# Attention: the second set of additions of halves moves from VectorE to GpSimd

### What is the reference?

```python
q = (query @ Wq + bq).reshape(n, b, H, D).transpose(1, 2, 0, 3)      # k and v in the same way
q, k = sigmoid(q), sigmoid(k)
sink_incoming     = 1.0 / (dot(q + EPS, k.sum(axis=2) + EPS) + EPS)
source_outgoing   = 1.0 / (dot(k + EPS, q.sum(axis=2) + EPS) + EPS)
conserved_sink    = dot(q + EPS, (k * source_outgoing[..., None]).sum(axis=2) + EPS) + EPS
conserved_source  = clip(dot(k + EPS, (q * sink_incoming[..., None]).sum(axis=2) + EPS) + EPS, -1, 1)
sink_allocation   = sigmoid(conserved_sink * (float(n) / float(hw)))
source_competition = softmax(conserved_source / temperature) * float(c)
kv  = einsum('bhsd,bhse->bhde', k, v * source_competition[..., None])
out = einsum('bhnd,bhde->bhne', q, kv) * sink_incoming[..., None] * sink_allocation[..., None]
out = out.reshape(b, n, c) @ Wo + bo
t = t + (query + out)
t = t + ffn(layer_norm(t))        # a product with the signs of the weights, clipped and rounded
```

### What does the change do?

GpSimd makes the first addition for odd n as well, with the same wait for the product, and VectorE's own is gone. The waits of all others stand as they were: VectorE's product for n still waits until the first addition of the same buffer is done, and `sumA` for those of both.

```diff
@@ VectorE, weigh(i, c)
                     tt(l2[:, n % 2, :], wb[n % 2][:, :], v[:, c, :], ALU.mult).then_inc(wb_free, 1)
-                    if n % 2:
-                        dve.wait_ge(wb_free, no + 1)
-                        need(dve, up_ready, no - 1)
-                        pr_ = prod[1]
-                        tt(half[1], pr_[:, 0:2, :], pr_[:, 2:4, :], ALU.add).then_inc(half_ready[1], 1)
@@ GpSimd, add_up(i, c)
                     hf = half[n % 2]
-                    if n % 2 == 0:
-                        pool.wait_ge(wb_free, no + 1)
-                        need(pool, up_ready, no - 1 if c or n else no)
-                        tt(hf, prod[0][:, 0:2, :], prod[0][:, 2:4, :], ALU.add).then_inc(half_ready[0], 1)
+                    pool.wait_ge(wb_free, no + 1)
+                    need(pool, up_ready, no - 1 if c or n else no)
+                    tt(hf, prod[n % 2][:, 0:2, :], prod[n % 2][:, 2:4, :], ALU.add).then_inc(half_ready[n % 2], 1)
                     pool.wait_ge(half_ready[n % 2], PAIR // 2 * i + NB // 2 * c + n // 2 + 1)
                     tt(up[:, c, n * W:(n + 1) * W], hf[:, 0, :], hf[:, 1, :], ALU.add).then_inc(up_ready, 1)
```

### What does the profiler show before the change?

One profiled execution on the slowest core, in us unless ns is written; L12 is line 12 of the kernel. 1 busy time (PEld: TensorE's weight loads), 2 busy tenths in 40 slices (PEclk: granted clock), 3 DMA queues, 4 the chain that ended last, 5 costly groups with the idle time before them and its releaser, 6 DMA issues. The chain is left out here.

```text
span 11407.3 us, 125234 instructions
## 1 busy us (share of the span) xinstructions
PE 9321.1 (82%) x28836; PEld 3801.1 (33%) x28836; DVE 9541.7 (84%) x9102; ACT 6683.6 (59%) x10154; POOL 8037.8 (70%) x4118
## 2 busy tenths in 40 slices
PE   3887888888888888888888888888769888888887
PEld 1222222222222222222222222222235555555554
DVE  5998898998989999999889998998947777777776
ACT  3677676766766767677767676777623333333332
POOL 2888888888888889888888888888822233332322
PEclk8899999999999999999999999999989999999998
DMA  5333334333434344333333443333310000000000
GB/s 168 91 94 93 98 95 102 97 99 90 101 89 101 94 106 101 94 96 95 96 96 97 103 103 92 96 95 97 90 51 27 24 24 24 24 24 25 26 24 20
DMA packets 525406, 902.30 MB, mean 79 GB/s; under 512 B 65400, under 2 KB 203808, under 8 KB 522400
## 3 DMA queue, kind: packets, MB, share of 16 engines
q1 hardware_dynamic: 524576, 893.08, 30.5%
HBM read 545.76 MB, written 75.50 MB: 54 GB/s over the span
## 5 line engine op out<-in xcount | busy, mean ns | idle before, releaser
L956 POOL TENSOR_TENSOR hc<-h,cq 128x1024 f32<-128x1024 f32 x2048 | 4801.9, 2361 | 789.9 <-DVE h L814 627.6
L704 ACT ACTIVATE dA<-dt,A 128x512 f32<-128x512 f32 x4096 | 2781.8, 687 | 2339.2 <-DVE h L814 2302.8
L814 DVE TENSOR_TENSOR_SCAN h<-dA,state,dbx 128x512 f32<-128x512 f32 x3072 | 3732.3, 1266 | 277.4 <-ACT dA L704 274.4
L564 PE MATMUL yp<-hc,both 128*64 128x512 f32 x8192 | 2254.9, 646 | 964.3 <-POOL hc L956 963.5
L796 DVE TENSOR_TENSOR dbx<-u,bB 128x1024 f32<-128x1024 f32 x1536 | 1872.0, 1219 | 359.9 <-PE bB L554 219.1
L1916 POOL TENSOR_TENSOR a_half<-a_l 128x256 f32<-128x256 f32 x256 | 193.5, 756 | 1728.5 <-DVE a_l L1777 1728.5
L814 DVE TENSOR_TENSOR_SCAN h<-dA,state,dbp 128x512 f32<-128x512 f32 x1024 | 1255.6, 1268 | 91.4 <-POOL dbp L946 91.4
L946 POOL TENSOR_TENSOR dbp<-u,bq 128x1024 f32<-128x1024 f32 x512 | 1207.3, 2358 | 154.6 <-DVE h L814 95.7
L564 PEld LDWEIGHTS yp<-hc,both 128*64 128x64 f32 x8192 | 452.2, 139 | 2542.9 <-POOL hc L956 1649.2
L554 PE MATMUL bB<-dbc,sel 128*128 128x512 f32 x2048 | 1293.1, 717 | 3.3 <-DVE dbx L796 3.3
L468 PE MATMUL bP<-xc,w_xp 128*128 128x512 f32 x512 | 368.5, 859 | 486.1 <-ACT xc L660 486.1
(11 more groups left out here) (244 smaller groups left out, 14533.8 us busy)
## 6 DMA issues: line engine op xcount, KB each, us to landing
cq<-cd SPq DMA_DIRECT2D x1024, 256.0 KB, 4.0
bq<-cd SPq DMA_DIRECT2D x1024, 128.0 KB, 4.2
dt<-dt SPq DMA_DIRECT2D x512, 256.0 KB, 4.4
u<-u SPq DMA_DIRECT2D x512, 256.0 KB, 4.8
xs<-in_x_dram SPq DMA_DIRECT2D x16, 2048.0 KB, 7.7
xn<-in_x_dram SPq DMA_DIRECT2D x32, 1024.0 KB, 5.4
xr<-in_x_dram SPq DMA_DIRECT2D x32, 1024.0 KB, 5.3
x<-xr SPq DMA_DIRECT2D x32, 1024.0 KB, 5.7
```

Source lines behind the costliest of these rows:

```text
L564: ins = mm(yp[m * HALF:(m + 1) * HALF, s % 2, :], k["both"][:, :], hc[s % HR][:, m, :], start=False, stop=(s >= NS - 2))
L704: A(dA[:, m, :], dt2[q][:, s % 2, m, :], ACT.Exp, scale=k["A"][:, s % 2 * NM + m, s // 2:s // 2 + 1]).then_inc(dA_ready, 1)
L814: nc.vector.tensor_tensor_scan(h[s % HR][:, m, :], dA[:, m, :], src[:, m, :], start, ALU.mult, ALU.add).then_inc(scan_done, 1)
L956: tt(hc[s % HR][:, :, :], h[s % HR][:, :, :], cq[part % 2][:, kk % CPAIRS, :].unsqueeze(1).broadcast_to([P, NM, T]), ALU.mult).then_inc(hc ...
```

### How long did it take before?

| | |
|---|---|
| time, median of 3 | 11400.96 us (11392.08 to 11407.11) |
| profiled execution, its own time | 11409.0 us |
| its span | 11407.3 us |
| PE / DVE / ACT / POOL busy over the span | 82% / 84% / 59% / 70% |
| attention, 9000 to 9200 us: PE / DVE / POOL busy of 200 us | 178.36 / 140.20 / 55.78 us |
| attention, 11000 to 11200 us: PE / DVE / POOL busy of 200 us | 179.87 / 146.92 / 66.45 us |
| `a_half<-a_l` on POOL, line 1916, 9000 to 11000 us | 176 instructions, mean 758 ns |
| `a_half<-a_l` on DVE, line 1782, same window | 176 instructions, mean 567 ns |
| `a_up<-a_half` on POOL, line 1918, same window | 352 instructions, mean 580 ns |

### What did the forecast say?

TensorE was taken to bound the attention stage: 0.4 us gained at its first wait, sumA 1.1 us later at the second, net about 0.9 us later in 30 units, 27 us, giving 11428 us (range 11395 to 11465 us).

### Did it help?

Change in run time: +0.54%.

| | before | after |
|---|---|---|
| median | 11400.96 us | 11466.26 us (11452.18 to 11466.49) |
| ratio, 95% interval | | 1.0054 (1.004 to 1.0069) |
| span of the profiled execution | 11407.3 us | 11464.8 us |
| DVE / POOL busy over the span | 9541.7 / 8037.8 us | 9401.4 / 8206.5 us |
| attention stage, from the start of VectorE's last instruction of the first stage (line 845) to that of its last rounding | 11395.54 - 8342.53 = 3053.0 us | 11453.03 - 8341.97 = 3111.1 us |

The kernel became slower by half a per cent. In the profiles the spans differ by 57.5 us and the attention stages by 58.1 us, so all of it is in the attention stage. VectorE lost 140 us of work and GpSimd gained 169 us; neither number says why the end came later. The waits do.

A forecast was written before the change was run, and what follows sets the result against it.

The forecast's parts named there:

- TensorE bounds the stage, so only its waits count.: Attention stage: VectorE waits for TensorE after the weights' spread; only two places moving TensorE's waits in a unit's weighing count.
- TensorE's first wait becomes about 0.4 us shorter: TensorE's 3.82 us idle before weigh(2)'s first product: without weigh(1)'s last odd addition, everything up to that product comes 0.4 us earlier.
- GpSimd's four additions and three sums in the third weighing take about 4.5 us: In weigh(2), 4 x 0.8 + 3 x 0.45 from GpSimd's start, ending at 9610.9; sumA comes 1.1 us later.
- From `sumA` on all goes as before.: After sumA, 1.1 us late, the first products of weigh(3) move from 9612.10 to about 9613.2, the second ending at 9614.5.
- TensorE has little time in hand at the last spread.: At the spread needing weigh(3)'s first products: TensorE arrives at 9613.1, is released about 9614.6; before, it went on at 9613.94.
- 30 x 0.9 = 27 us: Over the 30 units with both parts, TensorE goes on about 0.9 us later in each: 11428 us, slower by 0.24%.
- The strongest way to the other side: GpSimd's additions run faster without VectorE's, sumA hardly late: 30 x 0.4 = 12 us less, 11389 us; chance of faster 0.06.
- An extra idle spell that lowers the granted clock would cost more.: Another idle spell that lowers the granted clock again would cost more than forecast; no size or separate chance given.

### Why the prediction had the direction and the mechanism, but half the size

**The main cause of the slowdown** is a wait of VectorE for GpSimd in one place. `sumA`, a sum in two steps for the normalisation of a later unit, writes the same buffer as the products of the weights with `v`. So it waits for the last of four additions of halves in the third of a unit's four weighings, which GpSimd now makes all by itself, one behind the other. It starts 5.41 us after that weighing's first product where it started 3.73 us after it, and so late that its second step meets GpSimd's additions of the output and is stretched from 0.83 to 1.66 us. The products of the fourth weighing come behind it, and TensorE waits for them before it can make its last spread of weights (0.78 and 0.20 us in one unit, where it had no wait). With the change in the third weighing alone the attention stage was 57.8 us longer; with the change everywhere else it was 27.7 us shorter; and with the whole change but `sumA` made in place in the buffer of the squares that it adds up, it was 27.3 us shorter. The whole change made it 58.1 us longer; that this is so near to 57.8 us is partly chance, as the first of these kernels lacked a gain that the whole change has, and ran faster in the output projection, which was not changed.

Point by point:

- *TensorE bounds the stage, so only its waits count.* Borne out so far as VectorE's amount of work did not count: it lost 140 us, and the kernel still became slower by 0.54% (0.40 to 0.69%). TensorE also waits for VectorE in the output projection, about 3.1 us a unit in all, but as long before as after.
- *TensorE's first wait becomes about 0.4 us shorter, because the last odd addition of the second weighing is gone from in front of `centreA`, VectorE's subtraction of a mean.* Right: 3.82 us became 3.32 us, and it stayed 3.82 us when only the third weighing was changed.
- *GpSimd's four additions and three sums in the third weighing take about 4.5 us from the first product's end, so `sumA` is late.* Right, and well sized: they took 4.38 us, and with the 0.4 us by which the weighing began earlier, the forecast put `sumA` 1.5 us later against the first product, and it was 1.68 us. GpSimd's last sum of the unit did keep its distance from the output projection, 3.95 us (9643.24 to 9647.19).
- *From `sumA` on all goes as before.* This is the step that failed. The forecast moved `sumA` and its second step later as they were, and did not look at what GpSimd does at the new time: its additions of the output, `a_y`, which had begun when the second step was under way (9611.32 against 9611.08), now begin before it (9633.26 against 9634.42). From the sum's start to the next product it took 0.13 + 0.84 = 0.97 us more. With `a_y` moved behind the last weighing, and nothing else touched, the second step took 0.69 us and the time fell from 11466.26 to 11423.49 us.
- *TensorE has little time in hand at the last spread.* Too little was taken: 0.77 us of the delay was absorbed there in the mean of 26 units (2.52 us from the first product of the fourth weighing to the end of the last spread before, 1.75 us after). The forecast had read one unit, in which only some 0.3 us was to spare; it was among the tightest, as the units before ranged from 2.03 to 3.00 us.
- *30 x 0.9 = 27 us.* The terms as measured, for one unit: 1.68 later start, 0.97 longer sum, -0.77 slack, -0.38 up to `centreA`, 0.23 in the two stretches behind, together 1.73 us; 30 x 1.73 = 52 us of the 58 us of the stage. The net of 0.9 us was mis-sized by the missing 0.97 us above all; by luck the slack, taken too small, gave about half of that back. The 52 us leave 6 us of the stage unaccounted for, and the 11466.26 us lie at the upper end of the range given, just above its 11465 us.
- *The strongest way to the other side, a GpSimd that is faster when VectorE makes none.* It was not: its addition of 128x256 took 0.72 to 0.73 us in the third weighing, where VectorE now made none, as in the old kernel (0.72 and 0.74 us).
- *An extra idle spell that lowers the granted clock would cost more.* The new waits of 0.78 and 0.20 us did not lower it: the four matmuls behind them took 1.18 us, as those behind the last spread did before.

How the stretched step comes about can be followed in the start times of one unit. The sum's first step ran from 9633.03 to 9634.38. GpSimd's first `a_y` lasted from 9633.26 to 9635.53; an `a_y` that meets nothing takes 1.26 us (2.52 us for two in the kernel with the sum in place), and 1.15 us of it lie behind the first step. The second step, begun at 9634.42, ended at 9636.08, which is 0.55 us behind the end of that `a_y` and leaves it most of its 0.69 us; the second `a_y`, begun at 9635.49, ended at 9637.20, another 1.12 us on. These times fit instructions that take turns and hardly overlap; no row shows an instruction being held. The Trainium skill, page "SBUF — State Buffer", section "Who interferes with whom", states that a VectorE instruction with two SBUF inputs contends with a GpSimd instruction that reads SBUF, that the port pair which the two share is an exclusive lock, and that the order of issue decides which of them blocks. The trace agrees in the main: 3.94 us for two `a_y` and 1.66 us for the second step, against 2.52 and 0.69 us alone. VectorE's products took 0.69 us each whether or not GpSimd was adding; one of their inputs is in PSUM.

What stays open: the stretch from the output projection to the next unit moved between 24.74 and 25.49 us among kernels whose work there is the same. It holds two waits of TensorE, and behind them, in most units, a spell at a lower granted clock. The waits are the same in all six kernels, 3.1 us in the mean of 26 units. What differs is the mean granted clock of the stretch, 0.91 before and with the whole change and 0.93 to 0.95 in the other four, and the time in which TensorE is busy, 21.6 and 21.8 us against 21.0 to 21.2 us. So the clock is the likely cause of the difference, though no run changed it by itself. The stretch accounts for 0.4 us a unit in the two kernels that became faster, which gained 0.9 us where 0.5 us was forecast, and for most of the rest where moving `a_y` gave 48 us and its own step 29 us. What sets the length of the spell was not tried.

### What carries over to other kernels?

Before an operation is moved to a slower engine off the critical path, list everything that waits for its result or for its buffer, not only its consumer: here the consumer had some 4 us to spare, and an unrelated sum that reused the buffer had none. A delayed instruction also gets new neighbours, so its duration has to be read again at its new time, from a row in which both engines were busy. Once the wait is named, the repair can be a buffer: with the sum in place the same move of work made the kernel faster than before by 0.28% (0.17 to 0.39%). The old kernel with the sum in place alone was not run.

### What did the runs show of the hardware?

After its wait ahead of the third weighing's spread TensorE came back at a lower granted clock. The view by windows, first in the kernel after and then in the one before:

```profile
core 0: us, PE busy (x) PEld busy (x) DVE busy (x) ACT busy (x) POOL busy (x), PEclk, DMA share, GB/s
9628.40:9633.70 5.30, 5.30 (x24) 3.94 (x25) 2.56 (x4) 0.05 (x1) 4.99 (x9) 0.50 0.02 3
```

```profile
9606.80:9611.00 4.20, 3.98 (x17) 2.73 (x18) 3.87 (x6) 0.10 (x1) 4.00 (x6) 0.63 0.01 4
9637.00:9643.00 6.00, 6.00 (x10) 2.27 (x8) 4.30 (x5) 0.00 (x0) 0.00 (x0) 0.58 0.01 3
9574.00:9580.00 6.00, 6.00 (x32) 5.00 (x31) 3.58 (x7) 3.59 (x6) 0.00 (x0) 1.00 0.00 0
```

A granted clock of 0.50 is the lower level, 1.2 GHz, all through; 1.00 is 2.4 GHz. The lower stretches follow waits of 3.32, 3.82 and 2.29 us; the wait of 0.84 us ahead of 9582.84 in the kernel before was not followed by slower matmuls (four of 512 columns took 1.17 us from 9583.49 on). A wait of 2.29 us was not always followed by a lower stretch: in another unit of the kernel after, the 11.31 us behind it, up to the next unit, were all at 2.4 GHz.

```profile
9291.37 1.05 PE L1344 MATMUL a_bg<-a_prd,a_put 128*32 128x512 f32 x4 [2.29 <-DVE a_prd L1702]
```

```profile
9291.37:9302.68 11.31, 11.28 (x37) 3.47 (x37) 9.46 (x12) 0.00 (x0) 1.08 (x1) 1.00 0.01 1
```

So a wait of TensorE can cost more than its length. In the kernel after, the lower clock behind the first wait cost nothing at the last spread: TensorE arrived late there, and waited 0.78 us even so.

For an addition of 128x512 with both inputs in SBUF, GpSimd took 1.26 us and VectorE 0.69 us when the other was not in the way, a ratio of 1.8. The Trainium skill, page "GPSIMD Engine Reference", section "Elementwise — side-by-side cycle accounting", gives a ratio of 1.96 for a float32 addition of 2048 elements; the trace agrees roughly at this smaller size.
